# Deformable convolution: a new order for the x distances, the strip tests and the weight splits on VectorE

**Profiler page.** The page is one execution under the profiler, slowest core; times in us unless marked ns, Lnnn a source line. Parts: engine busy times, 40 slices in busy tenths (PEclk is TensorE's granted clock), DMA queues, the critical chain, the costliest instruction groups (busy, mean ns, idle before and its releaser), DMA issues. The chain is left out here.

```text
span 590.7 us, 19848 instructions; the slowest of 8 cores (588.8 to 590.7 us)
## 1 busy us (share of the span) xinstructions
PE 540.1 (91%) x7746; PEld 465.0 (79%) x7746; DVE 432.8 (73%) x642; ACT 410.8 (70%) x732; POOL 329.4 (56%) x199
## 2 busy tenths in 40 slices
PE   8978999899999999999999999988899777898886
PEld 7557988899999998999999999865787556566565
DVE  2896989978887887888888878766672676262645
ACT  4878877888879978978879844363755647363345
POOL 1058989779879798799799798010102323002010
PEclk9979999999999999999999999999999968999999
DMA  8100000000000000000000000071000000091000
GB/s 236 61 0 2 3 3 2 2 3 2 3 3 4 2 2 3 3 2 3 2 3 2 4 2 2 3 178 37 2 1 19 2 4 3 1 311 49 1 2 20
DMA packets 2508, 14.59 MB, mean 25 GB/s; under 512 B 784, under 2 KB 1168, under 8 KB 1936
## 3 DMA queue, kind: packets, MB, share of 16 engines
q1 hardware_dynamic: 2416, 13.31, 8.0%
HBM read 13.04 MB, written 0.26 MB: 23 GB/s over the span
## 5 line engine op out<-in xcount | busy, mean ns | idle before, releaser
L1058 POOL TENSOR_TENSOR l_wgt<-l_hx,l_hy 128x1024 f32<-128x1024 f32 x144 | 290.4, 2048 | 34.5 <-ACT l_hx L941 18.3
L830 PE MATMUL l_banks<-l_vs,l_wgt_t 128*64 128x88 f32 x4608 | 192.0, 241 | 4.0 <-DVE l_picked L1161 3.7
L830 PEld LDWEIGHTS l_banks<-l_vs,l_wgt_t 128*64 128x64 f32 x4608 | 178.6, 137 | 16.4 <-issue 15.3
L966 ACT ACTIVATE l_wgt_t<-l_banks 128x1024 f32<-128x1024 f32 x144 | 145.5, 1029 | 62.3 <-PE l_banks L817 62.2
L1161 DVE TENSOR_TENSOR l_picked<-l_banks,l_pick 128x704 f32<-128x704 f32 x144 | 127.1, 883 | 37.3 <-PE l_banks L830 37.3
L817 PE MATMUL l_banks<-cst,l_wgt 128*128 128x128 f32 x1152 | 143.6, 277 | 3.4 <-ACT l_wgt_t L966 3.1
L817 PEld LDWEIGHTS l_banks<-cst,l_wgt 128*128 128x128 f32 x1152 | 125.4, 142 | 13.3 <-issue 6.1
L1167 DVE TENSOR_REDUCE l_core<-l_picked 128x8 f32<-128x792 f32 x128 | 123.5, 966 | 0.0
L936 ACT ACTIVATE l_hx<-l_om,cst 128x144 f32<-128x144 f32 x192 | 75.2, 522 | 0.0
L207 ACT ACT_TABLE_LOAD x17 | 21.8, 1283 | 20.1 <-PEq L196 5.8
L941 ACT ACTIVATE l_hx<-l_hx 128x1152 f32<-128x1152 f32 x24 | 27.9, 1164 | 0.5
(11 more groups left out here) (423 smaller groups left out, 800.0 us busy)
## 6 DMA issues: line engine op xcount, KB each, us to landing
conv<-in_conv SPq DMA_DIRECT2D x1, 4096.0 KB, 19.4
bands<-in_bands SPq DMA_DIRECT2D x1, 3072.0 KB, 17.8
late<-in_late SPq DMA_DIRECT2D x1, 2496.0 KB, 13.7
conv<-in_conv SPq DMA_DIRECT2D x1, 1024.0 KB, 6.4
x<-in_x SPq DMA_DIRECT2D x2, 256.0 KB, 4.2
cst<-in_cst SPq DMA_DIRECT2D x1, 374.5 KB, 7.6
early<-in_early SPq DMA_DIRECT2D x1, 344.0 KB, 5.3
rows<-in_rows SPq DMA_DIRECT2D x1, 344.0 KB, 6.1
```

What stands on the lines that cost most here:

```text
L830: last = pe.matmul(val[n % 2][a:a + MT_COLS, p, 0:SC], wgt_t[:, n % TBUF, p, a:a + MT_COLS], vs[:, g].rearrange("p c k -> p (c k)"), start ...
L966: act.activation(wgt_t[:, n % TBUF], flip[n % 2], ACT.Copy).then_inc(evacuated, 1)
L1058: pool.tensor_tensor(wgt[:, n % WBUF], hx[:, i // 2 % 2, i % 2 * HPT + u * UP:i % 2 * HPT + (u + 1) * UP, :].unsqueeze(2).broadcast_to([P, ...
```

**Starting point.**

| | before |
|---|---|
| time, median of 2 runs | 594.77 us (593.72 to 595.82) |
| profiled execution: its time / span of its slowest core | 592.25 us / 590.7 us |
| busy over the span: PE / DVE / ACT / POOL | 91% / 73% / 70% / 56% |
| 36 to 44 us: PE busy, granted clock | 5.88 of 8.00 us, 0.79 |
| 44 to 50 us: PE busy, granted clock | 4.32 of 6.00 us, 1.00 |
| 50 to 60 us: PE / DVE / ACT / POOL busy | 10.00 / 7.71 / 8.03 / 9.01 us |
| 60 to 70 us: PE / DVE / ACT / POOL busy | 9.72 / 10.00 / 8.35 / 9.74 us |
| 250 to 300 us: PE / DVE / ACT / POOL busy | 49.95 / 44.49 / 40.23 / 46.56 us |

**Reference program.**

```python
G, K = (16, 3); P = K * K; GC = C // G
xproj = xn @ inp_w + inp_b
x1 = depthwise_conv3x3(xn, dw_w) + dw_b
x1 = gelu(ln(x1, dwln_g, dwln_b))
offset = x1 @ off_w + off_b
m = softmax((x1 @ mask_w + mask_b).reshape(B, H, W, G, P), axis=-1)
...
x0, y0 = floor(px), floor(py)                  # px, py: grid + point + offset
v = (1-wy)*(1-wx)*gather(y0, x0) + (1-wy)*wx*gather(y0, x0+1) \
  + wy*(1-wx)*gather(y0+1, x0) + wy*wx*gather(y0+1, x0+1)
core = (v * m[..., None]).sum(4)
xh = xh + core @ out_w + out_b
```

**Patch.**

`distance_x(0, 0)` goes ahead of the softmax steps of tiles 0 and 1, and `add_conv(1)` ahead of it; `distance_x(0, 1)` follows `add_bias(2)`; `distance_x(1, 0)` moves behind the first `pick_strip`. The reciprocals of the second half's norm go ahead of the memsets. The strip test becomes eleven `tensor_scalar` comparisons, behind the norm's scaling for tile 0 and spread over units 4, 5 and 6 later. The exponentials of tiles 0 and 1 go behind the second half's squares on ScalarE. TensorE gets five filler matmuls and does `offsets(2, 3)` behind the variances. Sums and reciprocals of the first softmax move to units 3 and 5, two steps of the second from units 2 and 4 to 6 and 8, and each low weight is split in two halves.

```diff
@@ TensorE
                 convolve(1, pe_taps[2:])
+                keep_busy(pe, banks[:, 1, 0:2 * P], cst[:, 0:2 * P], 5)
                 for n in range(2, PARTS):
                     pe.wait_ge(dw_done, n + 1)
                     pe.wait_ge(biased, n - 1)
                     norm2.centre(pe, n)
-                offsets(range(2, NT // 2))
                 for n in range(2, PARTS):
                     pe.wait_ge(biased, n)
                     norm2.variance(pe, n)
+                offsets(range(2, NT // 2))
@@ ScalarE
-                others = {HU + 2: lambda: located.exponentials(act, 1)}
+                others = {HU + 3: lambda: located.exponentials(act, 1)}
...
-                located.exponentials(act, 0)
                 opening()
                 for n in range(2, PARTS):
                     norm2.square(act, n)
+                located.exponentials(act, 0)
@@ VectorE
-                def which_strip(i):
-                    dve.wait_ge(located.k_rounded, part(i))
-                    dve.tensor_tensor(pick[:, i % 2], points(located.strip, i, 0).unsqueeze(2).broadcast_to([P, HPT, NS]),
-                                      const(cst, "iota_s").unsqueeze(1).broadcast_to([P, HPT, NS]), ALU.is_equal).then_inc(pick_ready, 1)
+                def which_strip(i, k):
+                    if k == 0:
+                        dve.wait_ge(located.k_rounded, part(i))
+                    dve.tensor_scalar(pick[:, i % 2, :, k], points(located.strip, i, 0), float(k), None, ALU.is_equal).then_inc(pick_ready, 1)
...
-                def low_weights(m):
-                    high, low = split.parts(m)
+                def low_weights(m, h):
+                    high, low, whole = (w[:, h * HID // 2:(h + 1) * HID // 2] for w in (*split.parts(m), split.whole(late, m)))
                     dve.wait_ge(w_high, m + 1)
-                    dve.tensor_tensor(low, split.whole(late, m), high, ALU.subtract).then_inc(w_low, 1)
+                    dve.tensor_tensor(low, whole, high, ALU.subtract).then_inc(w_low, 1)
...
-                others = dict(zip((2, 4, 2 * HU + 4, 2 * HU + 5), later))
+                others = dict(zip((6, 8, 2 * HU + 4, 2 * HU + 5), later))
+                others.update(zip((3, 5), begin[6:]))
...
-                others.update((n, lambda m=m: low_weights(m)) for m, n in zip(range(split.count), range(8 * HU + 4, units, HU)))
+                for h, first in enumerate((8 * HU + 1, 8 * HU + 3)):
+                    others.update((n, lambda m=m, h=h: low_weights(m, h)) for m, n in zip(range(split.count), range(first, units, HU)))
...
                 for step in begin[:4]:
                     step()
                 opening()
+                add_conv(1)
+                distance_x(0, 0)
                 for step in begin[4:6]:
                     step()
-                add_conv(1)
                 add_bias(2)
+                distance_x(0, 1)
+                for n in range(2, PARTS):
+                    norm2.inverse(dve, n)
                 dve.wait_ge(biased, len(projected))
                 dve.memset(vs[0:W, :, :, 0], 0.0).then_inc(edges, 1)
                 dve.memset(vs[P - W:P, :, :, NS - 1], 0.0).then_inc(edges, 1)
-                for piece in range(PIECES):
-                    distance_x(0, piece)
-                for n in range(2, PARTS):
-                    norm2.inverse(dve, n)
                 dve.wait_ge(bias_ready, 2 + NT)
                 for t in range(first, NT // 2):
                     places_of(t)
                 for n in range(2, PARTS):
                     norm2.scale(dve, n)
-                which_strip(0)
-                distance_x(1, 0)
+                for k in range(NS):
+                    which_strip(0, k)
                 for t in range(NT // 2, NT):
                     places_of(t)
-                for step in begin[6:]:
-                    step()
                 for n in range(units):
                     i, u = n // HU, n % HU
                     if u == 0:
-                        dve.wait_ge(pick_ready, i + 1)
+                        dve.wait_ge(pick_ready, (i + 1) * NS)
                     pick_strip(n, i, u)
...
-                    if u == 7 and i + 2 < 2 * BY_COLUMN:
+                    if n == 0:
+                        distance_x(1, 0)
+                    elif u == 7 and i + 2 < 2 * BY_COLUMN:
                         distance_x(i + 2, 0)
                     elif u == 1 and i + 1 < 2 * BY_COLUMN:
                         distance_x(i + 1, 1)
-                    elif u == 6 and i + 1 < 2 * NT:
-                        which_strip(i + 1)
+                    elif u in (4, 5, 6) and i + 1 < 2 * NT:
+                        for k in range((u - 4) * 4, min((u - 3) * 4, NS)):
+                            which_strip(i + 1, k)
```

More of the change, by code:

```diff
@@ L1173, in normalize_points @@
                     dve.tensor_tensor(c, c, located.rtotal[:, i // 2, i % 2 * HG:(i % 2 + 1) * HG].unsqueeze(2).broadcast_to([P, HG, GC]), ALU.mult).then_inc(normed, 1)
-                def low_weights(m):
-                    high, low = split.parts(m)
+                def low_weights(m, h):
+                    high, low, whole = (w[:, h * HID // 2:(h + 1) * HID // 2] for w in (*split.parts(m), split.whole(late, m)))
                     dve.wait_ge(w_high, m + 1)
-                    dve.tensor_tensor(low, split.whole(late, m), high, ALU.subtract).then_inc(w_low, 1)
+                    dve.tensor_tensor(low, whole, high, ALU.subtract).then_inc(w_low, 1)
+                begin = located.dve_steps(dve, 0)
                 later, row_of_tile, shares_of_tile = located.dve_steps(dve, 1)
-                others = dict(zip((2, 4, 2 * HU + 4, 2 * HU + 5), later))
+                others = dict(zip((6, 8, 2 * HU + 4, 2 * HU + 5), later))
+                others.update(zip((3, 5), begin[6:]))
                 for t in Located.TILES[1]:
@@ L1191, in _ @@
                 dve.wait_ge(om_read, first)
-                begin = located.dve_steps(dve, 0)
                 for step in begin[:4]:
@@ L2333, in program @@
             fetched = [(taps[:, :, :, :, :].rearrange("p n a q y -> p (n a q y)"), bands_in)]
-            norm_mlp(nc, "l0m", next0, split.tiles[0], "L0_mlp_b1", split.tiles[1], "L0_mlp_b2", vecs, cst, (split.low, split.count), None, (fetched, bands_loaded), lambda pool: positions(pool, pos, rel))
+            norm_mlp(nc, "l0m", next0, split.tiles[0], "L0_mlp_b1", split.tiles[1], "L0_mlp_b2", vecs, cst, (split.low, 2 * split.count), None, (fetched, bands_loaded), lambda pool: positions(pool, pos, rel))
             Phase.clear(nc)
```

**Effect.** Slower: a run takes 15.0% more time than it did.

The changed kernel takes 684.11 us (median of 11 runs, 678.31 to 687.04) against 595.01 us for the kernel before (10 runs): ratio 1.150, interval 1.146 to 1.154. It is slower by about 89 us. The profiled execution took 680.03 us, with a span of 678.5 us.

What follows compares the result with a forecast made beforehand. The prediction took TensorE to bound the units, busy 49.95 of 50 us from 250 to 300 us. It summed 594.77 - 0.4 (opening) - 1.4 (later holes) = 593.0 us, with a range of 590.0 to 595.8 us.

Steps and rivals of the forecast that it cites:

- The eleven small tests together should cost about what one large one did: VectorE's strip tests: splitting the one large test into eleven small ones was to leave their total cost about the same.
- The strongest way to the other side: VectorE, 60 to 70 us: added work and costlier tests make its picks hold TensorE about 3 us more; 597.5 us.
- The opening, first product 2.6 us earlier: Opening: reciprocals done near 35.3 us, not 37.99 us, so the first product starts about 2.6 us before its 49.25 us.
- The gain given back by the third x distance: Opening: the distance behind the first pick delays ScalarE's fourth evacuation to near 51.5 us, giving back most of 2.6 us.
- the 0.4 us that I had left: Opening: the part of the 2.6 us earlier start expected to remain after the third x distance's delay.
- Holes in TensorE's work filled for 1.4 us: Later units: small tests and halved splits remove about 1.4 of 3.4 us that TensorE stood in four waits for picks.

**Why the prediction was wrong.**

The prediction was 593.0 us, with a range of 590.0 to 595.8 us; measured were 684.11 us.

**The main cause.** The eleven small strip tests cost 88 of the 89 us. With one large test put back and all else of the change kept, the kernel took 596.0 us; with only the small tests put into the kernel before it took 686.06 us. They cost that much because a small test that meets a running product of GpSimd stands until that product of 1.9 us has ended: in a row of four they took 1978 ns at the median, and 219 ns where GpSimd was idle. Whether a test waits hangs on its form: with one unused element behind each row of 8 points in their output, the same 176 instructions take at most 288 ns beside the same products, and the kernel takes 596.33 us. Tests with two inputs in SBUF waited as these did (683.43 us), and picks and reductions never did. What fits all of it is a second SBUF port of VectorE, shared with GpSimd and held by one engine for a whole instruction, which only some forms of instruction need; the profile shows the waits, not the port itself.

**"The eleven small tests together should cost about what one large one did": the step that failed.** It stood there without a reason. The tests do have the same elements, 11 times 72 being the 792 of the large one. That is not far off where no test waits: with padded rows they cost 30.1 us in all, against 22.3 us for the 16 large ones. But the price beside GpSimd goes by the count of instructions. A large test waits for GpSimd once, and the trace of before showed it, as the same instruction took 966 to 2595 ns:

```profile
L1138 DVE TENSOR_TENSOR l_pick<-l_strip,cst x16: 966/1200/2595, 40.8 to 359.0; 128x792 f32<-128x792 f32 x16
```

Of eleven small tests, each may wait, and while they do, TensorE has no picks, frees no bank, and GpSimd goes on until its four buffers are full. In the opening it was 12.97 us for eleven tests against 2.60 us for one; over the whole kernel it was some 5.6 us for every half tile (89 us over 16 half tiles), part of it paid through TensorE's clock, which after such a stall was at 0.53 of full speed for 6 us.

**"The strongest way to the other side", 597.5 us: the right place, the wrong size.** It had the tests cost more than the one and VectorE's picks hold TensorE about 3 us more in all; they held it 60.1 us in place of 3.7 us. The profile before had what was needed for the real price: the x distances, also with two SBUF inputs, took 1344 to 3057 ns for at most 1152 elements, while the picks, with one input in PSUM, never left 872 to 894 ns:

```profile
L1129 DVE TENSOR_TENSOR l_hx<-l_om,cst x8: 1344/1872/3057, 32.7 to 97.1; 128x1152 f32<-128x1152 f32 x7, 128x640 f32<-128x640 f32 x1
```

```profile
L1161 DVE TENSOR_TENSOR l_picked<-l_banks,l_pick x144: 872/881/894, 50.8 to 379.9; 128x704 f32<-128x704 f32 x144
```

An operation whose duration varies by a GpSimd instruction, beside one that never varies, was the sign.

**The opening, first product 2.6 us earlier: wrong as the kernel stood, and too small without the waiting tests.** In the changed kernel the product started at 51.63 us, 2.4 us later than the 49.25 us of before, behind the eleven tests. With padded rows it started at 45.71 us, 3.5 us earlier.

**The gain given back by the third x distance: the right wait, its time by luck.** I had ScalarE's fourth copy start near 51.5 us; with padded rows it starts at 51.56 us, after a wait of 5.70 us for the distance. But two errors cancel in this: the first pick came at 47.25 us and not at 48.2 us, and the distance behind it took 2.34 us and not 1.34 us, 1 us more, as an instruction with two SBUF inputs beside GpSimd, the same wait that the tests met in the changed kernel. With that distance put back ahead of the offsets ScalarE's wait is gone, and cores 0 and 1 were 4 to 5 us shorter (584.0 and 585.3 us against 589.2 and 589.0 us). What I missed is that TensorE's clock falls in the gap: from 54 to 60 us it was 0.66 of full speed, where it was 1.00 with the distance put back, and the products there took 4.32 us in place of 2.65 us. So nothing was kept of the 0.4 us that I had left: they started at 54.58 us, 0.85 us later than the 53.73 us of before.

**Holes in TensorE's work filled for 1.4 us: too much.** With padded rows the products stood 2.9 us for VectorE's picks, against 3.7 us on the page of before, a gain of 0.8 us. Without the small tests' waits, the whole change can't be told from no change: 0.15% slower (interval 0.11% faster to 0.40% slower), not 0.3% faster. With the third distance left where it was as well, a core with a clock of 0.965 or more took 585.2 us at the median against 590.4 us in the kernel before: the other moves together were worth some 5 us a core, more than the forecast, and the small tests and that one move hid it.

**What to carry to other kernels.**

Where GpSimd runs long instructions without a pause, count VectorE's instructions of the forms that waited here (two SBUF inputs, or a `tensor_scalar` from SBUF to SBUF with 72 elements in and 72 out), and not their elements: each may cost a whole GpSimd instruction. Do such work in few large instructions, or give it a form that doesn't wait, as the output in 9 rows of 8 or an input in PSUM did here. In a profile, look at the minimum and the maximum of a group and not at its mean: two values apart by one GpSimd instruction are the sign of this wait.

**What the runs showed of the hardware that I had not expected.**

- The two engines take turns, and VectorE loses nearly all of them: in four tests in a row (the first 1771 ns, the others 1977 to 1985 ns) GpSimd began its next product before the next test got its turn, though VectorE was ready all along. In that trace 40 tests began within 0.05 us behind the start of a product and stood until its end; four, such as one of 220 ns at 74.81 us, got through at once, and there GpSimd's product took 1969 ns in place of about 1915 ns.
- It does not matter how little VectorE asks for: tests of 72 elements, 219 ns by themselves, took 1978 ns at the median of such a row.
- One unused element in a row of 88 decides between the two. The price of the form that does not wait is 275 in place of about 220 ns for each test.
- GpSimd's product of 512 elements takes 1068 ns and that of 1024 takes 1951 ns, so cutting it in two costs it 9% and relieves VectorE little: 89 tests took over 600 ns in place of 54, each about half as long.
